# Selecting stacked heads with 32-row matmuls into a pair of banks evicted together

**Profile.** How to read it: one execution, slowest core, us unless ns; L and a number is a source line. 1 busy time by engine, 2 the same in 40 slices (tenths; PEclk the granted TensorE clock), 3 DMA queues, 4 the chain that set the end, 5 groups by cost and what they waited for, 6 DMA issues and landing times.

```text
span 295.5 us, 4914 instructions; the slowest of 8 cores (289.6 to 295.5 us)
## 1 busy us (share of the span) xinstructions
PE 253.4 (86%) x1733; PEld 147.1 (50%) x1733; DVE 195.3 (66%) x514; ACT 144.6 (49%) x230; POOL 51.8 (18%) x99
## 2 busy tenths in 40 slices
PE   0477479697999999998999799999998899989995
PEld 0354258472445454554655354554554345656673
DVE  2838979674338586669799777998995002346874
ACT  2473310202687666855666463656557787522100
POOL 2640662313633313300000000000000001011000
PEclk9995559999999999977599957999999999999999
DMA  5798400000212000000000000000000000000000
GB/s 160 182 283 215 158 0 2 1 3 4 83 59 71 2 0 0 1 3 2 0 2 0 4 0 3 0 2 2 2 2 2 3 3 0 2 0 2 18 33 20
DMA packets 7593, 9.85 MB, mean 33 GB/s; under 512 B 1445, under 2 KB 5678, under 8 KB 7566
## 3 DMA queue, kind: packets, MB, share of 16 engines
q1 hardware_dynamic: 7470, 9.24, 11.0%
q0 software_dynamic: 96, 0.26, 0.4%
HBM read 8.91 MB, written 0.52 MB: 32 GB/s over the span
## 4 chain that ended last, share of the span: by engine, by line
PE 68%; DVE 15%; issue 6%; DMA 4%; ACT 3%; POOL 1%; SPq 1%; DVEq 0%; ACTq 0%; POOLq 0%
PE psum L1082 13%; PE psum L1190 10%; PE psum L1258 7%; PE psum L1132 7%; PE psum L1168 6%; PE psum L1104 3%; PE psum L1111 3%; PE psum L1122 3%; PE psum L1029 3%; DMA xs<-x_dram 3%; DVE pmax L1495 2%; DVE unread_max L1498 2%; PE psum L1036 2%; DMA qs<-mrow 2%; PE psum L1116 2%
## 5 line engine op out<-in xcount | busy, mean ns | idle before, releaser
L898 ACT ACTIVATE prob<-psum 128x1024 f32<-128x1024 f32 (+15 forms) x86 | 70.7, 846 | 45.8 <-PE psum L1178 45.1
L1495 DVE TENSOR_REDUCE pmax<-psum 128x1 f32<-128x512 f32 x96 | 61.1, 684 | 12.1 <-PE psum L1082 12.1
L1082 PE MATMUL psum<-ks,qs 64*128 64x512 f32 x160 | 61.8, 533 | 5.3 <-DVE pmax L1498 2.5
L1498 DVE CUSTOM_DVE_ANT_0 unread_max<-psum,mask_q 128x512 f32<-128x512 f32 x64 | 41.7, 686 | 12.0 <-PE psum L1082 11.8
L1168 PE MATMUL psum<-qs,ks 64*128 64x192 f32 (+15 forms) x256 | 43.3, 347 | 4.4 <-DMA qs<-mrow 3.6
L1082 PEld LDWEIGHTS psum<-ks,qs 64*128 64x128 f32 x160 | 25.1, 204 | 29.4 <-issue 27.0
L1190 PE MATMUL psum<-prob,vg 128*17 128x512 f32 (+15 forms) x512 | 39.7, 414 | 0.0
L1168 PEld LDWEIGHTS psum<-qs,ks 64*128 64x128 f32 x256 | 28.7, 204 | 15.8 <-ACT prob L898 6.2
L1132 PE MATMUL psum<-part,select 128*128 128x512 f32 x80 | 25.5, 446 | 0.0
L1258 PE MATMUL psum<-wet_r,ks 128*128 128x512 f32 x96 | 25.2, 407 | 0.0
L885 ACT ACTIVATE ks<-psum,ones_row 128x512 fp32r<-128x512 f32 x32 | 20.4, 686 | 7.4 <-PE psum L1132 7.4
(11 more groups left out here) (179 smaller groups left out, 338.8 us busy)
## 6 DMA issues: line engine op xcount, KB each, us to landing
trig<-trig_dram SPq DMA_DIRECT2D x5, 512.0 KB, 3.4
xs<-x_dram SPq DMA_DIRECT2D x4, 512.0 KB, 7.5
wet_s<-wet_dram SPq DMA_DIRECT2D x4, 512.0 KB, 8.1
x_own<-x_dram SPq DMA_DIRECT2D x4, 128.0 KB, 6.9
out<-x_own SPq DMA_DIRECT2D x4, 128.0 KB, 1.7
wr_s<-wr_dram SPq DMA_DIRECT2D x1, 256.0 KB
mask_q<-mask_q_dram SPq DMA_DIRECT2D x1, 256.0 KB, 6.7
wo_s<-wo_dram SPq DMA_DIRECT2D x1, 256.0 KB, 6.6
```

Source lines behind the costliest of these rows:

```text
L898: act.activation(prob[:, n % NPB, 2 * p:2 * p + 2, c0:Q], psum[:, 2 * p:2 * p + 2, c0:Q], ACT.Exp, scale=SCALE).then_inc(c_exp, 1)
L1082: pe.matmul(psum[:, slot.bank, :], qs[rows, ga, a * P:(a + 1) * P], ks[rows, ga, c * BLK:(c + 1) * BLK], start=True, stop=True).then_inc(c ...
L1495: dve.reduce_max(best, psum[:, slot.bank, :], AX_X).then_inc(c_read, 1)
L1498: dve.tensor_tensor_reduce(out=unread_max[:, slot.n % 2, :], in0=psum[:, slot.bank, :], in1=mask_q[:, :], scale=1.0, scalar=LOWEST, op0=AL ...
```

**Starting point.**

| what | value |
|---|---|
| time, median of 3 | 297.33 us |
| profiled execution | 297.62 us; span of its slowest core (core 3) 295.5 us |
| spans of the 8 cores | 289.6 to 295.5 us |
| mean granted TensorE clock | 0.925 (core 3) to 0.953 |
| TensorE busy | 253.4 us, 86% |
| VectorE busy | 195.3 us, 66% |
| ScalarE busy | 144.6 us, 49% |
| selections L1132 | 80 matmuls, 25.5 us busy |
| evictions to `ks` L885 | 32, 20.4 us busy |
| the selections' first and last start | 76.8 and 133.1 us |

**Computes.**

```python
x = x + 0.5 * ffn(layernorm(x))
x = x + attn(layernorm(x))          # x: (2, 2048, 256)
x = x + 0.5 * ffn(layernorm(x))

def attn(x):                        # 16 heads of 16
    cq, ckv = gelu(x @ wq + bq), gelu(x @ wkv + bkv)          # width 64
    q = gelu(concat([cq @ wqc + bqc, rope(x @ wqr + bqr)]))   # 128 + 128
    k = gelu(concat([ckv @ wkc + bkc, rope(x @ wkr + bkr)]))
    v = ckv @ wv + bv
    # heads split off q, k, v; causal
    return softmax(q k^T / 4) v  @ wo + bo

def ffn(x):                         # 8 experts of 256 x 256
    mask = softmax(x @ Wr.T + br) > 0.5
    return sum over e of (x @ We[e].T + be[e]) * mask[e]
```

**Modification.** A group's two stacks are now made together. The selection matrix is 32 rows long (the two heads' 16 rows each) and is used at four row offsets; each matmul contracts over just the 32 rows that hold its two heads, so it is 32x512 where it was 128x512. The number of matmuls is the same, 80. The two stacks go to banks 2 and 3, and ScalarE evicts both with one instruction of 128x1024. Values have bank 4 alone, maxima of this stage banks 5, 6, 7. The order is made anew by the greedy model with a cost of 0.5 for a group's selections and 1.05 for its eviction. GpSimd builds the smaller selection matrix in two more additions, with a smaller memset and smaller copies.

```diff
-SHARED_EARLY = (3, 6, 7)
-RING_BANKS = (2, 4, 5)
-STACKS = G * PAIRS
+SHARED_EARLY = (5, 6, 7)
+STACK_BANKS = 2
+VALUE_BANK = 4
+ROW_GROUP = 2 * HD
...
-            left = [(z, p) for z in range(2) for p in range(4) if ("sel", r, z, p) not in done]
+            left = [g for g in range(G) if ("sel", r, g) not in done]
             if left:
-                z, p = left[0]
-                if (f"l{z}", r) in done:
-                    found.append((max(done[f"l{z}", r], ring_free()), 4, ("sel", r, z, p)))
+                g = left[0]
+                if (f"l{g // 2}", r) in done:
+                    found.append((max(done[f"l{g // 2}", r], stack_free), 4, ("sel", r, g)))
...
-            _, r, z, p = step
-            ga = 4 * z + p
-            run("act", ("evac", r, ga), ended, 0.64)
-            ring.append(("evac", r, ga))
+            _, r, g = step
+            run("act", ("evac", r, g), ended, 1.05)
+            stack_free = done["evac", r, g]
             if r:
-                waiting.extend((ga // PAIRS, r - 1, a, ga % PAIRS) for a in range(r - 1, QT))
-                waiting.sort(key=lambda w: (w[0], w[1]))
+                waiting.extend((g, r - 1, a, p) for a in range(r - 1, QT) for p in range(PAIRS))
+                waiting.sort(key=lambda w: (w[0], w[1], w[2]))
...
-            select = sbe("select", [P, 2, 2, PAIRS * 2, P], F32R)
+            select = sbe("select", [P, 2, 2, P], F32R)
+            halves = sbe("halves", [P, 2, 2, HD])
+            folded = sbe("folded", [P, 2, HD])
...
-                    pool.memset(select[:, :, :, :, :].bitcast(F32), 0.0).then_inc(s_base, 1)
+                    pool.memset(select[:, :, :, :].bitcast(F32), 0.0).then_inc(s_base, 1)
                     pool.memset(vg[:, :, :, HD:VC], 1.0).then_inc(s_later, 1)
+                    heads = ident[:, :].rearrange("p (a e i) -> p a e i", e=2, i=HD)
+                    pool.tensor_tensor(halves[:, :, :, :], heads[:, 0:2], heads[:, 2:4], ALU.add).then_inc(s_base, 1)
...
+                    pool.tensor_tensor(folded[:, :, :], halves[:, 0], halves[:, 1], ALU.add).then_inc(s_base, 1)
...
-                            pool.tensor_copy(select[:, kind, low, :, at:at + HD], heads[:, :, e, :]).then_inc(s_later, 1)
+                            pool.tensor_copy(select[:, kind, low, at:at + HD], folded[:, e, :]).then_inc(s_later, 1)
...
-                    _, r, z, p, bank, _ = e
-                    ga = 4 * z + p
-                    act.wait_ge(bs["sel_mm"], count_stacked(r, ga))
+                    _, r, g = e
+                    act.wait_ge(bs["sel_mm"], count_stacked(r, g))
+                    of, to = psum[:, STACK_BANKS:STACK_BANKS + PAIRS, :], slice(g * PAIRS, (g + 1) * PAIRS)
                     if r:
-                        act.activation(ks[:, ga, (r - 1) * BLK:r * BLK], psum[:, bank, :], ACT.Identity, bias=ones_row[:, :]
+                        act.activation(ks[:, to, (r - 1) * BLK:r * BLK], of, ACT.Identity, bias=ones_row[:, :]
                                        ).then_inc(bs["stacked"], 1)
                     else:
-                        act.copy(qs[:, ga, :], psum[:, bank, :]).then_inc(bs["stacked"], 1)
+                        act.copy(qs[:, to, :], of).then_inc(bs["stacked"], 1)
...
-                    _, r, h, bank, last_step = e
+                    _, r, h = e
                     pe.wait_ge(bs["cc"], r + 1)
-                    ring_read(pe, last_step)
+                    after(pe, bs["v"], 2 * (r - 1) + h)
                     for t in range(2):
-                        last = pe.matmul(psum[:, bank, t * E:(t + 1) * E], ccT[:, r % 2, (2 * h + t) * P:(2 * h + t + 1) * P], wv_s[:, :],
+                        last = pe.matmul(psum[:, VALUE_BANK, t * E:(t + 1) * E], ccT[:, r % 2, (2 * h + t) * P:(2 * h + t + 1) * P], wv_s[:, :],
                                          start=True, stop=True)
                     last.then_inc(bs["v_mm"], 1)
                 elif e[0] == "sel":
-                    _, r, z, p, bank, last_step = e
+                    _, r, g = e
+                    z = g // 2
                     pe.wait_ge(bs[f"l{z}"], r + 1)
-                    if r == z == p == 0:
+                    if r == g == 0:
                         pe.wait_ge(ff["owned"], 2)
-                    ring_read(pe, last_step)
+                    after(pe, bs["stacked"], G * r + g)
                     for low in range(2):
-                        last = pe.matmul(psum[:, bank, :], select[:, int(r > 0), low, p, :], part[:, z, low, :],
-                                         start=(low == 0), stop=(low == 1))
+                        for p in range(PAIRS):
+                            at = ROW_GROUP * (PAIRS * (g % 2) + p)
+                            rows = slice(at, at + ROW_GROUP)
+                            last = pe.matmul(psum[:, STACK_BANKS + p, :], select[rows, int(r > 0), low, :], part[rows, z, low, :],
+                                             start=(low == 0), stop=(low == 1))
                     last.then_inc(bs["sel_mm"], 1)
```

More of the change, by code:

```diff
@@ L102, in block_steps @@
     done = {}
-    ring, early = [], []
+    early = []
     folded = False
+    stack_free = value_free = 0.0
     def run(engine, name, ready, cost):
@@ L109, in give_ropes @@
     def give_ropes(until):
-        while ropes and done["added", ropes[0]] <= until and (ropes[0] == 0 or ("sel", ropes[0] - 1, 1, 3) in done):
+        while ropes and done["added", ropes[0]] <= until and (ropes[0] == 0 or ("sel", ropes[0] - 1, G - 1) in done):
             r = ropes.pop(0)
@@ L114, in give_ropes @@
             run("pool", ("l1", r), done["h1", r], 1.3)
-    def ring_free():
-        return done[ring[-len(RING_BANKS)]] if len(ring) >= len(RING_BANKS) else 0.0
     def candidates():
@@ L132, in candidates @@
             if ("plain", r) not in done:
-                if ("ccT", r) in done and (r == 0 or ("sel", r - 1, 0, 3) in done) and (r < 2 or ("v", r - 1, 1) in done):
+                if ("ccT", r) in done and (r == 0 or ("sel", r - 1, 1) in done) and (r < 2 or ("v", r - 1, 1) in done):
                     found.append((done["ccT", r], 1, ("plain", r)))
@@ L139, in candidates @@
                 if ("ccT", r) in done:
-                    found.append((max(done["ccT", r], ring_free()), 5, ("v", r, left[0])))
+                    found.append((max(done["ccT", r], value_free), 5, ("v", r, left[0])))
                 break
         for r in range(ROUNDS):
-            left = [(z, p) for z in range(2) for p in range(4) if ("sel", r, z, p) not in done]
+            left = [g for g in range(G) if ("sel", r, g) not in done]
             if left:
-                z, p = left[0]
-                if (f"l{z}", r) in done:
-                    found.append((max(done[f"l{z}", r], ring_free()), 4, ("sel", r, z, p)))
+                g = left[0]
+                if (f"l{g // 2}", r) in done:
+                    found.append((max(done[f"l{g // 2}", r], stack_free), 4, ("sel", r, g)))
                 break
@@ L150, in candidates @@
             g, c, a, p = entry
-            built = done["evac", c + 1, g * PAIRS + p]
+            built = done["evac", c + 1, g]
             two = early[-len(SHARED_EARLY) + 1] if len(early) >= len(SHARED_EARLY) - 1 else 0.0
@@ L194, in block_steps @@
             run("act", ("vg", *step[1:]), ended, 0.64)
-            ring.append(("vg", *step[1:]))
+            value_free = done["vg", *step[1:]]
         elif kind == "sel":
-            _, r, z, p = step
-            ga = 4 * z + p
-            run("act", ("evac", r, ga), ended, 0.64)
-            ring.append(("evac", r, ga))
+            _, r, g = step
+            run("act", ("evac", r, g), ended, 1.05)
+            stack_free = done["evac", r, g]
             if r:
-                waiting.extend((ga // PAIRS, r - 1, a, ga % PAIRS) for a in range(r - 1, QT))
-                waiting.sort(key=lambda w: (w[0], w[1]))
+                waiting.extend((g, r - 1, a, p) for a in range(r - 1, QT) for p in range(PAIRS))
+                waiting.sort(key=lambda w: (w[0], w[1], w[2]))
     if not folded:
@@ L208, in block_steps @@
     order.append(("m_turn", 0))
[L209 to L218, removed]
+    return order
 def attention_steps():
@@ L587, in count_pv, with count_stacked @@
             return FIRST_UNIT[g] + u + 1
[L589 to L598, removed]
+        def count_stacked(r, g):
+            return G * r + g + 1
         def spread_bank(n):
@@ L718, in chosen_pool @@
                 if i == 0:
-                    pool.wait_ge(s_base, BASE + 2)
+                    pool.wait_ge(s_base, BASE + 3)
+                    pool.tensor_tensor(folded[:, :, :], halves[:, 0], halves[:, 1], ALU.add).then_inc(s_base, 1)
                     pool.tensor_tensor(ones_row[:, :], ones_two[:, 0:1], ones_two[:, 1:2], ALU.add).then_inc(s_later, 1)
-                    heads = ident[:, :].rearrange("p (a e i) -> p a e i", e=2, i=HD)
+                    pool.wait_ge(s_base, BASE + 4)
```

(10 more changed lines are left out.)

**Predicted.** TensorE was taken to set the time, busy all 49 us from 76 to 125 us at clock 1.00. The sum was 297.3 - 9 (selections) + 2.7 (given back) = 291.0 us, range 286.5 to 296.5.

**After the run.** The kernel now needs 4.5% more time.

The changed kernel took 310.2 us (median of 4 runs, 309.13 to 311.69) against 297.12 us for the kernel before beside it: ratio 1.045, 95% interval 1.039 to 1.051, so 13 us slower. Its profiled execution took 311.69 us, and its cores' spans are 299.8 to 309.6 us (median 305.5, before 292.9).

The account below looks back on a forecast made before the run.

Parts of the forecast that it names:

- A group's selections fall from 1.13 to 0.67 us: Four selection matmuls on different 32-row slices run side by side: 2 x 0.24 us plus 0.19 us of unhidden loads.
- 20 groups save 9.2 us: Selections over five rounds of four groups: 20 x 0.46 us off TensorE's time, or 5.4 us at 0.86 us a group.
- The pair of banks costs a cycle of 2.0 us against 1.56: Between groups, waiting for the previous eviction: 0.67 + 1.03 + 0.3 us, the gap mostly filled by projections, values and maxima.
- this term of 2 to 3 us: Given back for unfilled bank waits, a less filled last round with clock gaps, and maxima left for later.
- the few maxima left for later: A shorter stage leaves a few maxima pairs for later, 0.43 us each, inside the 2 to 3 us given back.
- The way to slower: Unfilled cycle: 16 key groups pay 0.44 us more each, gaps halve the stage's clock; about 301 us, slower at 0.11.
- ScalarE's saving: Stack evictions: one of 1.03 us replaces two of 1.27 us together, 0.24 x 20 = 4.8 us less, off the path.

Follow-up runs that it names:

- the slices twice: Changed kernel with each group's four 32-row selection matmuls issued twice, the first four being overwritten: 321.5 us, ratio 1.081.

**Why the prediction was wrong.**

The forecast was 291.0 us (286.5 to 296.5), faster with a chance of 0.78. The kernel takes 310.2 us.

**The main cause found for the 13 us is the end of the new order of work, which the prediction didn't read: about 7 of them.** The order was made anew for selections in groups of two stacks. In it the folding of the first heads' maxima comes behind the last selection and not ahead of it, so the first scores start 9.4 us after that selection instead of 4.7. It makes two maxima fewer in the stage, which moves every later head group's maxima closer to its scores: TensorE waits 6.8 us for them instead of 3.6, and the scores take 122.6 us instead of 116.2. With only that end changed (the folding ahead of the last two groups' selections, the last values between them, two maxima more in the stage), slices and pair of banks kept, the kernel took 305.0 us, and the ratio to the kernel before fell from 1.045 (1.039 to 1.051) to 1.020 (1.013 to 1.027), 2.5 points or 7 us. With full-height selections the same move took 4.7 points (1.057 to 1.010). The new order put into the kernel before, with nothing else, cost 2.2% (305.4 us): it reached the last selection 1.9 us sooner after the first projection and then lost 3.8 us up to the first scores and 7.4 us in the scores. The second part is the pair of banks, and it works on the same last round: added to the new order at full height it cost another 3.5 points (305.4 to 314.5 us).

Point by point:

- *A group's selections fall from 1.13 to 0.67 us.* Right: 0.66 to 0.67 us in the trace at full clock. At half clock a group took 1.24 us, more than the 1.13 us of before at full clock. The Trainium skill, "TensorE: Matmul & The Clock Gate", section "Why this matters for your kernels", says that a single matmul of 32 rows takes as long as one of 128, and that what is won comes from several at a time. By that rule, the trace agrees: six slice matmuls were done in 0.72 us.
- *20 groups save 9.2 us, as TensorE bounds the stage.* This failed first. With the new order and the pair of banks in both, the slices were worth 4.3 us (310.2 against 314.5 us with full height), and put alone into the kernel before they cost 3.7% (310.4 us). The stretch from the round of the queries to the last round's projection got only 3.4 us shorter (45.0 to 41.6), and the new order with full height and the pair has it at 41.9 us. The sum took the granted clock of 1.00 as given, and on 6 of 8 cores it fell to half between 75 and 90 us. That is the slices: with slices alone in the kernel before it fell there on all 8 cores. With full-height selections it fell there on none, and nor did it with the slices kept and two 128-row matmuls added to each group. Where it held, on cores 4 to 7 of the kernel with slices and the order's end changed, that stretch took 38.4 us against 41.9 us with full height. The Trainium skill, "TensorE: Matmul & The Clock Gate", section "Part 1: The HAM clock gate", ties the fall to 1.2 GHz to idle time; in the changed kernel TensorE was busy 3.87 of the 4.00 us before the fall (core 1), while with full height 3.67 of 4.00 us brought none, so the measurement decides.
- *The pair of banks costs a cycle of 2.0 us against 1.56, which other work fills, and the whole gives back 2 to 3 us.* The mechanism was right and its size was off: this term of 2 to 3 us is the other step that failed. With the pair of banks and its single eviction as the only change the kernel took 321.4 us, 7.7% more, with 2.43 us a group on the chain of selection, eviction (1.12 us), selection. The prediction named the last round as the place with the least filling, but priced it at a share of 3 us. The stretch from its projection to the last selection took 22.9 us instead of 18.7, and 27.8 us with the order's end changed and full height. What comes behind it, 4.7 us more to the first scores and 6.4 us more in the scores, had no term but the few maxima left for later. In the changed kernel the new order pays for most of this pair in rounds 0 to 3, by spending the values and projections there; what it spent is what the last round lacked.
- *The way to slower: unfilled cycles and half clock, 301 us.* It named the unfilled waits and the clock, and was still 9 us too low, for it left out the late folding and what that does to the scores.
- *ScalarE's saving is off the path.* Right as far as it goes: ScalarE's busy time fell (144.6 to 141.5 us) and no run shows a gain from it. But the single eviction holds both banks for 1.11 us, and TensorE waited for it 0.58 us at a time: a shorter total on the engine, a longer wait for the bank.

What is left of the change with the end of the order changed and full-height selections is 1.0% (302.1 us), with a last round of 27.8 us where it was 18.7. The slices cost another point there by the medians (305.0 us), whose intervals overlap slightly; why is open, as the cores whose clock held in the stage took no longer from the first projection to the last score (189.0 to 190.5 us) than those with full height (188.2 to 191.6 us). The changes interact, so the shares depend on what else is there: at the new order's end, full height was slower than slices (314.5 against 310.2 us), and with that end changed it was faster. The ring of three banks with slices and the new order wasn't run. Open stays why the clock fell later in some cores and how much of the scores' extra 6.4 us is the waits (3.2 us) and how much the half clock that follows them (some 7 us more of it).

**What to carry to other kernels.**

When a change lets a scheduler make the static order anew, read the new order first, and its last round above all: what was spent to fill the middle is missing at the end, and a reduction that the next stage waits for must not slip behind the last of the work it doesn't depend on. A buffer with several slots evicted one by one isn't replaced by one double slot evicted at once because the eviction's total is shorter: price the cycle of fill, evict, fill with nothing between. And work taken from a full TensorE stage isn't time saved until the granted clock of that stage is known to hold.

**What the runs showed of the hardware that wasn't expected.**

- The granted clock fell to half (1.2 GHz) though TensorE had hardly been idle ahead of it: in the changed kernel it was busy 3.86 or 3.87 of the 4 us before each early fall. From 75 to 90 us the clock fell on 23 of 32 cores in kernels with 32-row selections alone (6 of 8 in the changed one, 8 of 8 with slices alone, 5 of 8 with the slices twice, 4 of 8 with the order's end changed) and on 0 of 48 where the selections are full height or have two 128-row matmuls ahead. With the slices twice and with the 128-row matmuls TensorE had been busy alike, 3.86 of 4 us. So few rows favour the fall and don't force it. With the pair of banks as the only change, some cores fell later, from 90 us on, in the stretch with the unhidden evictions.
- Matmuls of 32 rows on different row slices overlap well (0.72 us for six of 512 columns), also when each pair adds into one bank.
- One eviction of 128x1024 across two banks took 1.11 us with the bias of ones and 1.01 us without it, against 1.27 us for two of 128x512 with the bias.
